# Nine of 13 key-feature summary tiles moved from the projections to the scores, their features kept in DRAM, and the experts' loops written out

**Profile.** How to read it: one execution, slowest core, us unless ns; L and a number is a source line. 1 busy time by engine, 2 the same in 40 slices (tenths; PEclk the granted TensorE clock), 3 DMA queues, 4 the chain that set the end, 5 groups by cost and what they waited for, 6 DMA issues and landing times. The chain is left out here.

```text
span 1483.8 us, 25737 instructions
## 1 busy us (share of the span) xinstructions
PE 1351.4 (91%) x9838; PEld 961.4 (65%) x9838; DVE 1051.1 (71%) x1921; ACT 833.3 (56%) x1176; POOL 385.2 (26%) x461
## 2 busy tenths in 40 slices
PE   3999999999999999999999799999899999767774
PEld 3747648548457467476484488888688888645552
DVE  4487596686785876976866667556556666569985
ACT  3494693783963945937838733433233333248875
POOL 1030232121211301321220124112122121237765
PEclk9999999999999999999999899999999999898875
DMA  7844916808628448269089383353523525100000
GB/s 213 280 184 140 329 56 209 328 5 282 252 62 305 171 119 316 104 198 330 10 260 308 102 212 91 86 139 96 127 75 79 144 74 133 58 1 8 15 8 28
DMA packets 118490, 220.26 MB, mean 148 GB/s; under 512 B 44168, under 2 KB 86352, under 8 KB 116336
## 3 DMA queue, kind: packets, MB, share of 16 engines
q1 hardware_dynamic: 117456, 216.21, 46.7%
q0 software_dynamic: 928, 2.62, 0.6%
HBM read 150.35 MB, written 68.45 MB: 147 GB/s over the span
## 5 line engine op out<-in xcount | busy, mean ns | idle before, releaser
L827 ACT ACTIVATE probs<-ps 128x1024 f32<-128x1024 f32 (+1 forms) x416 | 413.9, 1027 | 33.0 <-PE ps L695 33.0
L942 DVE TENSOR_SCALAR probs<-probs,prob_max 128x1024 f32<-128x1024 f32 (+1 forms) x416 | 335.8, 821 | 71.4 <-ACT probs L827 65.7
L712 PE MATMUL ps<-probs,vaug 128*32 128x256 f32 (+1 forms) x3328 | 264.2, 391 | 8.9 <-DVE probs L942 8.3
L695 PEld LDWEIGHTS ps<-qstk,kstk 64*128 64x128 f32 (+1 forms) x1664 | 120.1, 180 | 166.4 <-ACT probs L827 116.3
L695 PE MATMUL ps<-qstk,kstk 64*128 64x256 f32 (+1 forms) x1664 | 205.5, 327 | 3.8 <-ACT probs L827 2.8
L1224 ACT CAST h_hi<-hw 128x512 fp32r<-128x512 f32 x96 | 59.5, 620 | 205.1 <-DVE hw L1312 205.1
L1308 DVE TENSOR_TENSOR hu<-sg,wb 128x512 f32<-128x512 f32 x96 | 91.9, 958 | 85.3 <-ACT sg L1222 84.9
L1122 PE MATMUL ps<-xnT,whi_g 128*128 128x512 f32 x384 | 123.8, 404 | 13.7 <-POOL wlo_d L1356 7.4
L784 ACT ACTIVATE ek<-ps 128x256 f32<-128x256 f32 (+1 forms) x104 | 39.7, 382 | 159.1 <-PE ps L615 159.1
L1122 PE MATMUL ps<-xnT,whi_u 128*128 128x512 f32 x384 | 122.3, 400 | 6.0 <-DVE hw L1312 6.0
L1314 DVE TENSOR_TENSOR h_lo<-hw,h_hi 128x512 fp32r<-128x512 f32 x96 | 67.5, 703 | 65.9 <-ACT h_hi L1224 65.9
(11 more groups left out here) (234 smaller groups left out, 2658.5 us busy)
## 6 DMA issues: line engine op xcount, KB each, us to landing
kstk<-kparts SPq DMA_DIRECT2D x16, 3202.0 KB, 11.9
kparts<-kpart SPq DMA_DIRECT2D x64, 400.5 KB, 5.6
kparts<-kpart SPq DMA_DIRECT2D x64, 400.0 KB, 5.9
wb<-wT_rows SPq DMA_DIRECT2D x34, 384.0 KB, 5.4
ctxT_raw<-ctxT SPq DMA_DIRECT2D x16, 800.5 KB, 7.4
ctx<-ctx SPq DMA_DIRECT2D x8, 1536.0 KB
wb<-wT_rows SPq DMA_DIRECT2D x34, 256.0 KB, 5.1
qstk<-qparts SPq DMA_DIRECT2D x16, 512.0 KB, 4.6
```

The costliest lines, as they stand in the source:

```text
L695: mm = pe.matmul(ps[0:n, c:c + S], kstk[rows, h // 2, t * P:t * P + n], qstk[rows, h // 2, :], start=True, stop=True)
L712: mm = pe.matmul(ps[32 * j:32 * j + 32, c:c + S], vaug[0:n, t, h * VW:h * VW + 32], probs[0:n, u % PROBS, COL[j]:COL[j] + S], start=(t == ...
L827: act.activation(probs[0:n, u % PROBS, :], ps[0:n, c:c + 2 * BANK], ACT.Exp).then_inc(exp_done, 1)
L942: dve.tensor_scalar(probs[0:n, u % PROBS, :], probs[0:n, u % PROBS, :], PROB_MIN, w["prob_max"][0:n, c:c + 1], ALU.max, ALU.min).then_inc( ...
```

**Starting point.**

| | value |
|---|---|
| median of 3 runs | 1484.23 us (1482.41 to 1484.36) |
| profiled execution | 1485.79 us, span 1483.8 us |
| PE busy | 1351.4 us, 91% of the span |
| PE weight loads | 961.4 us, 65% |
| DVE busy | 1051.1 us, 71% |
| ACT busy | 833.3 us, 56% |
| POOL busy | 385.2 us, 26% |
| mean granted TensorE clock | 0.965 of full speed |
| HBM read, written | 150.35 MB, 68.45 MB |

**Task.**

```python
# first cross-attention, 16 heads of 16, for each batch
scores = clip(q @ k.T / 4, -50, 50); probs = softmax(where(mask, scores, -50))
ctx = probs @ v;  delta = layernorm(scale * (ctx @ Wo.T + bo)) * gamma + beta
# experts: top 8 of 32
for e in range(32):
    acc += (silu(x @ w_gate[e]) * (x @ w_up[e])) @ w_down[e] * weight[:, e]
# second cross-attention is linear: the context enters through a summary alone
k = feature_map(context @ Wk1.T)          # x + 1 where x > 0, else exp(x)
v = context @ Wv1.T
kv_summary = k.T @ v;  k_sum = k.sum(rows)   # per head
```

**Change tried.**

`STREAMED` = 9. ScalarE's queue writes the feature tiles 0 to 8 of a batch to DRAM as they are made, and their products leave the projections. SyncE reads them back into the same three buffers, behind the second key stack and the token loads and ahead of the next batch's context load. TensorE adds one to the summary after the units 8, 12, ... 40 of the scores; the tiles 9 to 12 stay where they were and now open the sum. Copying, turning and projecting the summary move to the projections of the next batch (for the last batch, to units 43 to 51). The hardware loops of the experts become Python loops, on all five engines (SyncE's is shown). Some semaphores are cleared or placed elsewhere, since the program now holds more of them.

```diff
--- before.py
+++ after.py
@@ -83,6 +83,8 @@
 AW = P + P // HD
 CCHUNK = [(0, 400), (400, 400), (800, 400), (1200, T - 1200)]
 SPLIT_AT, SPLIT_EVERY = 9, 2
+STREAMED = 9
+STREAM_AT, STREAM_EVERY = 8, 4
 KWRITE = [(0, 800), (800, T - 800)]
 LAG = 3
 PROBS = 4
...
@@ -466,6 +468,9 @@
     PLACE = {u: n for n, u in enumerate(ITEMS)}
     PER = [len(range(s, len(ITEMS), 4)) for s in range(4)]
     OUT_BANK = 5
+
+    def through(b, t):
+        return 16 * (b * (STREAMED // 3) + t // 3 + 1)
 
     def use(b, what):
         n = PLACE[what]
...
@@ -589,12 +597,18 @@
                         load_turned(sp, a, w, b + 1)
                     stack_keys(b, 1)
                     if b + 1 < B:
-                        sp.wait_ge(kc_done, (b + 1) * NT)
-                        load_context(sp, a, w, b + 1)
+                        sp.wait_ge(xnT_ready, b + 1)
                         load_tokens(b + 1)
                     if b >= 1:
                         sp.wait_ge(x1_out, 16 * b)
                         sp.dma_start(x_res[:, :, :], a["x"][b].rearrange("(n p) d -> p n d", p=P)).then_inc(x_res_in, 16)
+                    for j in range(STREAMED):
+                        sp.wait_ge(phi_out[j % 3], through(b, j))
+                        sp.wait_ge(kc_done, b * NT + NT - STREAMED + j - 2)
+                        sp.dma_start(phi[:, (NT + j) % 3, :], phi_dram[j]).then_inc(phi_in[j % 3], 16)
+                    if b + 1 < B:
+                        sp.wait_ge(kc_done, (b + 1) * NT)
+                        load_context(sp, a, w, b + 1)
                 sp.wait_ge(kc_done, B * NT)
                 sp.wait_ge(key_ready, B * 8)
                 expert_weights(sp, a, w["raw"], 0, w["raw_in"])
@@ -645,16 +659,37 @@
                                   lambda y, kt: wvk[y][:, kt, :]).then_inc(val_ready, 1)
 
                 def summary(b, t):
-                    pe.wait_ge(phi_ready, b * NT + t + 1)
-                    if t == 0:
+                    if t < STREAMED:
+                        pe.wait_ge(phi_in[t % 3], through(b, t))
+                        slot = (NT + t) % 3
+                    else:
+                        pe.wait_ge(phi_ready, b * NT + t + 1)
+                        slot = t % 3
+                    if t == STREAMED:
                         pe.wait_ge(ctx_in, 32 * b + 32)
                         if b > 0:
                             pe.wait_ge(kv_stored, b)
                     n = TROWS[t]
                     for i in range(KT):
-                        mm = pe.matmul(bank(6 + i, D + 1), phi[0:n, t % 3, i * P:(i + 1) * P], ctx[0:n, t, :],
-                                       start=(t == 0), stop=(t == NT - 1))
+                        mm = pe.matmul(bank(6 + i, D + 1), phi[0:n, slot, i * P:(i + 1) * P], ctx[0:n, t, :],
+                                       start=(t == STREAMED), stop=(t == STREAMED - 1))
                     mm.then_inc(kc_done, 1)
+
+                def turn_summary(b):
+                    pe.wait_ge(kc_copied, b + 1)
+                    for kt in range(KT):
+                        for i in range(KT):
+                            mm = pe.transpose(bank(6)[:, kt * D + i * P:kt * D + (i + 1) * P],
+                                              kc[:, i, kt * P:(kt + 1) * P], eye[:, :])
+                    mm.then_inc(kcT_ready, 1)
+
+                def project_summary(b):
+                    pe.wait_ge(kcT_copied, b + 1)
+                    for i in range(KT):
+                        for kt in range(KT):
+                            mm = pe.matmul(bank(7)[:, i * P:(i + 1) * P], kcT[:, kt, i * P:(i + 1) * P],
+                                           w["wv1"][:, kt, i * P:(i + 1) * P], start=(kt == 0), stop=(kt == KT - 1))
+                    mm.then_inc(kv_ready, 1)
 
                 def turn_tokens(b):
                     s = wait_bank(b, ("xturn", 0))
@@ -729,8 +764,13 @@
                                 project_out(pe, w, ps, b - 1, OUT_BANK)
                         else:
                             values(b, i)
-                            if i >= 2:
+                            if i - 2 >= STREAMED:
                                 summary(b, i - 2)
+                        if b >= 1:
+                            if n == 4:
+                                turn_summary(b - 1)
+                            if n == 8:
+                                project_summary(b - 1)
                         if b >= 2:
                             if n == 7:
                                 pe.wait_ge(ot_copied[0], b)
@@ -750,20 +790,13 @@
                             scores(b, u)
                         if u >= LAG:
                             weighted(b, u - LAG)
-                        if u == 4:
-                            pe.wait_ge(kc_copied, b + 1)
-                            for kt in range(KT):
-                                for i in range(KT):
-                                    mm = pe.transpose(bank(6)[:, kt * D + i * P:kt * D + (i + 1) * P],
-                                                      kc[:, i, kt * P:(kt + 1) * P], eye[:, :])
-                            mm.then_inc(kcT_ready, 1)
-                        if u == 10:
-                            pe.wait_ge(kcT_copied, b + 1)
-                            for i in range(KT):
-                                for kt in range(KT):
-                                    mm = pe.matmul(bank(7)[:, i * P:(i + 1) * P], kcT[:, kt, i * P:(i + 1) * P],
-                                                   w["wv1"][:, kt, i * P:(i + 1) * P], start=(kt == 0), stop=(kt == KT - 1))
-                            mm.then_inc(kv_ready, 1)
+                        if u >= STREAM_AT and (u - STREAM_AT) % STREAM_EVERY == 0 and (u - STREAM_AT) // STREAM_EVERY < STREAMED:
+                            summary(b, (u - STREAM_AT) // STREAM_EVERY)
+                        if b == B - 1:
+                            if u == 46:
+                                turn_summary(b)
+                            if u == 50:
+                                project_summary(b)
                         if b + 1 < B and UNITS <= u < UNITS + EARLY:
                             keys(b + 1, u - UNITS)
 
@@ -781,8 +814,14 @@
                     act.wait_ge(val_ready, b * NT + t + 1)
                     if b * NT + t - 1 > 0:
                         act.wait_ge(phi_ready, b * NT + max(t - 1, 0))
+                    if 2 <= t < STREAMED + 2:
+                        act.dma_start(phi_dram[t - 2], phi[:, (t - 2) % 3, :]).then_inc(phi_out[(t - 2) % 3], 16)
                     act.activation(ek[0:n, t % 2, :], bank(s)[0:n, D:2 * D], ACT.Exp)
                     act.activation(rk[0:n, t % 2, :], bank(s)[0:n, D:2 * D], ACT.Relu).then_inc(ek_done, 1)
+
+                def copy_turned_summary(b):
+                    act.wait_ge(kcT_ready, b + 1)
+                    act.copy(kcT[:, :, :].rearrange("p k d -> p (k d)"), bank(6)).then_inc(kcT_copied, 1)
 
                 def key_high(b, i):
                     mt, (c, n, skip) = i // 4, KCHUNK[i % 4]
@@ -807,6 +846,8 @@
                             key_high(b, i)
                         if what == "val":
                             exp_key(b, i)
+                        if b >= 1 and n == 5:
+                            copy_turned_summary(b - 1)
                         if b >= 2:
                             if n == 8:
                                 if b > 2:
@@ -825,9 +866,8 @@
                             act.wait_ge(probs_used, b * UNITS + u - PROBS + 1)
                         c = (u % 2) * 2 * BANK
                         act.activation(probs[0:n, u % PROBS, :], ps[0:n, c:c + 2 * BANK], ACT.Exp).then_inc(exp_done, 1)
-                        if u == 6:
-                            act.wait_ge(kcT_ready, b + 1)
-                            act.copy(kcT[:, :, :].rearrange("p k d -> p (k d)"), bank(6)).then_inc(kcT_copied, 1)
+                        if b == B - 1 and u == 47:
+                            copy_turned_summary(b)
 
             @block.vector
             def _(dve):
@@ -875,10 +915,29 @@
                                       bank(s, D)[0:n, :].rearrange("p (h d) -> p h d", d=HD),
                                       w["bv_bc"][0:n, :].rearrange("p (h d) -> p h d", d=HD), ALU.add
                                       ).then_inc(bank_free[s], 1)
-                    if b * NT + t - 2 > 0:
-                        dve.wait_ge(kc_done, b * NT + max(t - 2, 0))
+                    if t < 3:
+                        if b > 0:
+                            dve.wait_ge(kc_done, b * NT)
+                    elif t < STREAMED + 3:
+                        dve.wait_ge(phi_out[t % 3], through(b, t - 3))
+                    else:
+                        dve.wait_ge(kc_done, b * NT + t - 2 - STREAMED)
                     dve.scalar_tensor_tensor(out=phi[0:n, t % 3, :], in0=ek[0:n, t % 2, :], scalar=1.0,
```

(57 more changed lines are left out.)

**After the run.** New time over old: 1.139, so slower.

The changed kernel takes 1690.18 us (median of 4 runs, 1686.56 to 1692.5) against 1483.61 us before (median of 4 as well): a ratio of 1.139, 95% interval 1.138 to 1.141. It is 206.6 us slower. The time lies just above the predicted range of 1545 to 1685 us; the point was 1640 us.

What follows compares the result with a forecast made beforehand. It took TensorE as busy nearly throughout attention and the first streamed tile's load as setting the time. Eight batches at 20 us, less 2 us for loop turns, were added to the earlier time: 1640 us, range 1545 to 1685 us.

Steps and rivals of the forecast that it cites:

- this mechanism: Scores: the first streamed load, issued behind the second key stack, lands after it; TensorE's wait adds 13 us a batch on average.
- The row that it read: SyncE's queue, batch 5 before the change: a small load behind the second key stack keeps the queue in its issue 11.16 us.
- The step that failed: Whole attention: 8 batches x 20 us make 160 us, less 2 us for the six loop turns.
- the other work in the scores: Scores: all inserted tiles, less the summary's projection that leaves, add about 7 us a batch.
- an inserted tile: Scores: a tile takes TensorE 1.1 us; an insert of that length made ScalarE idle for 0.94 us.
- Six turns: Experts: hardware loops written out as Python loops save six loop turns, an estimated 2 us.
- The other case of the forecast: Scores: small phi loads overtake the key stack, but gaps hide none of the tiles; about 1515 us, no separate chance given.

**Why the direction was right and the size too small.**

**The main cause is that the first streamed load of each batch is issued behind the second key stack; it costs 107 of the 207 us.** The changed kernel issues it behind a key stack of 3.2 MB and two token loads, and it lands when they do: 12.3 us after its issue, where such a load takes 2.0 us in the median of the run. TensorE needs it after unit 8 of the scores and stood still for 93 us in eight waits. With the first three loads issued ahead of the stack the kernel took 1583.6 us; with the loads left behind it and the tiles used from unit 24 on it took 1580.5 us (one execution each); the changed kernel took 1690.2 us. The Trainium skill, "DMA: Bandwidth & Descriptors", section "Queues, rings and completion order", states that on each DMA engine descriptors are consumed in ring order. The trace agrees: in batch 5 the stack, the two token loads and the first streamed load land in the order of their issue, at 728.4, 729.1, 729.7 and 730.0 us.

What these runs show is that the order of issue costs the time. They don't show that SyncE's queue alone does it. The changed kernel's stores go out from ScalarE's queue, and the 13 of them that were issued within 5 us behind a key stack landed 8.1 to 11.4 us later, each 0.2 to 1.6 us after the stack. The DMA view of batch 6, from 809.3 to 812.9 us:

```profile
kstk<-kparts SPq DMA_DIRECT2D x1, 3202.0 KB, 11.4
phi_rows<-phi ACTq DMA_DIRECT2D x2, 128.0 KB, 9.5
```

The stack was issued at 809.4 us and landed at 820.8, the two stores were issued at 811.3 and 812.7 and landed at 821.2 and 821.9. So another engine's queue did not take small stores past the stack. A streamed load from another queue was not tried.

**The forecast named this mechanism, and its price came out in part by luck.** It put the wait at 13 us a batch, and the order of issue cost 13.3. But it meant the wait alone, which was 11.6 us a batch; the clock made up the rest. The wait was that short because the stores, which the forecast left out, brought TensorE to it later: without them it was 14.9 us a batch. It had put the tile's landing at 2 us behind the stack's, and 1.6 us were measured. The row that it read, a load held 11.16 us in its issue, was weaker evidence than it looked, since in the kernel before a context load of 1.5 MB stood between the stack and that load (its issue, and its size):

```profile
586.30 0.47 SPq L110 DMA_DIRECT2D ctx<-ctx  x1
ctx<-ctx SPq DMA_DIRECT2D x1, 1536.0 KB
```

In the changed kernel the first loads behind the stack were issued in about 0.5 us each, and landed late instead.

**Part of this price is the clock, which the forecast didn't name.** While TensorE waited in batch 5 the clock fell, and after it resumed the granted clock was 0.51 for 6.2 us, the 1.2 GHz level; the four products of a summary tile took 2.08 us and not 1.13. The windows view of the changed kernel, in the stretch up to the wait, in the wait, after it, and after that:

```profile
708.20:717.70 9.50, 8.29 (x82) 4.46 (x80) 6.27 (x10) 7.53 (x8) 0.00 (x0) 1.00 0.95 323
717.70:730.00 12.30, 0.68 (x10) 0.16 (x8) 1.51 (x3) 1.18 (x2) 0.51 (x1) 0.69 0.96 391
730.00:736.20 6.20, 6.15 (x34) 3.08 (x35) 1.26 (x2) 2.05 (x2) 0.00 (x0) 0.51 0.09 27
736.20:742.00 5.80, 5.80 (x64) 2.82 (x64) 3.08 (x5) 4.66 (x5) 1.05 (x2) 1.00 0.08 23
```

With the wait gone and all else kept, the scores of this batch fell from 77.5 to 62.1 us: 11.7 us are the wait, and the other 3.7 us are by the rows mostly the slow stretch (6.2 us at half clock, an estimated 3 us lost). The Trainium skill, "TensorE: Matmul & The Clock Gate", Part 1, states that an idle array is put at 1.2 GHz; the fall after the wait agrees.

**The step that failed: the sum had no term for the stores, nor for the loads behind the first.** The forecast added 13 us a batch for the first tile and 7 us for the other work in the scores, took off 2 us for the loops, and got 158 us. For these terms the runs give 151 us; the two that it left at nothing are 56 us, 33 for the stores and 23 for the loads. It reasoned on the stack's arrival as it was before the change, and the change put 9.4 MB of stores, in 72 of 128 KB, onto the same DMA engines in the projections. Leaving out the stores alone gave 1663.9 us, 26 us less. With the first loads ahead they cost 33 us (1583.6 against 1550.2 us), since then nothing hides them. They work in two ways, both in the profile. The chain from the key writes over the query stack to the second key stack, which decides when the first tile can land, grew by 4.5 us a batch and lost 3.4 of them with the stores. And VectorE, with three feature buffers, waits for a buffer to be stored before it can write the third next tile, 83 us in 42 waits. The projections of batch 5 grew from 46.9 to 50.7 us although nine tiles' products had left them, and without the stores they took 43.8 us. That VectorE's waits reach TensorE through the PSUM banks is argued from the waits in these projections, where TensorE stood 8.9 us with the stores and 3.9 us without. The loads cost another 23 us (1550.2 against 1527.0 us without any transfer), in the run without stores, which showed waits of 18 us for them at the first tile.

**The move itself: right that it gains nothing, and close in the scores.** The forecast put an inserted tile at 0.94 us, which is what ScalarE idled before the change behind the projection of the summary:

```profile
588.80 1.16 PE L764 MATMUL ps<-wv,kcT 128*128 128x128 f32 x8
```

With the move alone ScalarE idled 1.04 us for each tile, and the scores of batch 5 grew by 6.4 us where 7 were forecast. It gave the projections no gain, because the query stack holds the scores; the move alone made them 3.3 us shorter in batch 5, and gained nothing in batch 0, where TensorE waited 8.5 us for that stack. In all the move alone, with the loops written out, took 1527.0 us, 44 us over the kernel before: TensorE had almost no free time in the scores (54.25 of 55.80 us busy in batch 5), so a tile there costs nearly its whole length, and half of the room that it left in the projections is taken by waits, the last of them for the query stack.

**The loops.** Six turns were put at 2 us. The experts' products span 438.1 us with the loops and 437.6 us written out in the changed kernel, and 433.7 to 435.5 us in the five other runs with the loops written out. So the gain lies between 0.5 and 4.5 us, and no run changed the loops alone.

**The other case of the forecast.** For a first tile in time and nothing hidden it gave 1515 us. Its own 7 us a batch give 1538 us, and with the first loads ahead the kernel took 1583.6 us.

The sum by runs: 44 us the move, 23 us the loads, 33 us the stores, 107 us the first load's place; together 207 us. The parts depend on the order in which they are taken. The stores are worth 26 us while the first load's wait covers some of them. And with the stores and the first loads ahead, the scores of batch 5 take 62.1 us, as they do without any transfer (62.2 us), and the projections take 52.8 us and not 43.6: there the loads cost next to nothing, and the 23 us show only once the stores are gone. How these 23 us divide between the wait of 18 us and traffic was not tried.

**What to carry to other kernels.**

Before a small transfer is made urgent, look at what is issued ahead of it: here a load of 128 KB landed with the 3.7 MB ahead of it in its queue, and small stores from another queue landed with the stack too. A few loads issued earlier, or used later, were worth more than half of the loss. Moving work off one stage of a busy engine gains only if the other stage has idle time of that engine, and only if nothing else, here a chain of transfers, holds the end of the first stage; an insert whose price is already in the trace, like a 1.16 us product that made ScalarE idle for 0.94 us, says so before anything is built. Stores that make room have a price as well: the traffic beside other transfers, and a writer that waits for its buffer when there are only three.

**What the runs showed of the hardware that I had not expected.**

A store of 128 KB from ScalarE's queue took 5.9 us in the median and the loads of the same size from SyncE's queue 2.0 us: the stores run in the projections, where batch 5 shows a DMA share of 0.75, the loads mostly after the stacks are in. Right behind a key stack a store took 8.1 to 11.4 us, though it was issued from the other queue. And a wait of 11.7 us costs TensorE 6.2 us at half its clock afterwards, a few microseconds that no wait in the profile shows. The other seven batches too have a granted clock of 0.50 in the stretch about the end of the wait.
